# Dummy matmuls where attention has no filler left, and eight pairs of copies moved to ScalarE

### Which function is being tuned?

```python
q = (x @ Wq.T)   # 32 heads of 64
k = (x @ Wk.T); v = (x @ Wv.T)   # 8 heads of 64, each used by 4 query heads
scores = einsum("bqhd,bkhd->bhqk", q, k) / sqrt(64)      # causal, within a segment
attn = einsum("bhqk,bkhd->bqhd", softmax(scores), v) @ Wo.T
x = layernorm(x + attn)
h = fwht(x * SU_ug) / 64                                 # Walsh-Hadamard transform
up = h @ W_up.T * (Wscale_ug[:8192] * 64)
gate = h @ W_gate.T * (Wscale_ug[8192:] * 64)
f = fwht(silu(gate) * up * SU_dp) / 64
x = layernorm(x + f @ W_down.T * (Wscale_dp * 64))
```

### What does the change do?

`emit_filler` gets a third choice: when neither a Wq nor a Wo chunk is to be had and all 16 Wq tiles have been evacuated, it issues one dummy matmul, one row of weights by 64 columns against 512 columns of constants, into partitions 64 to 127 of the upper half of `pA`. Nobody reads the result. Further, the 16 copies of the second Hadamard step of the first half, `pB` to `b4`, are issued on ScalarE rather than VectorE, with the waits that go with them.

```diff
--- before.py
+++ after.py
@@ -493,9 +493,25 @@
         emit_loads()
         return True
 
+    dummy_st = {"armed": False}
+
+    def emit_dummy():
+        if len(q_evac) < 16:
+            return
+        if not dummy_st["armed"]:
+            P.wait("t", s_sc, q_evac[15])
+            dummy_st["armed"] = True
+        P.add("t", lambda t: t.matmul(
+            pA[64:128, 512:1024], onesblk[64:65, 0:64],
+            cst[64:65, 0:512], start=True, stop=True,
+            tile_position=(64, 64)))
+
     def emit_filler():
-        if not emit_wq_chunk():
-            emit_wo0_chunk()
+        if emit_wq_chunk():
+            return
+        if emit_wo0_chunk():
+            return
+        emit_dummy()
 
     def emit_norm_recips(pV, rpar):
         P.add("s", lambda s, _r=rpar, _p=pV: s.activation(
@@ -779,7 +795,7 @@
                 P.wait("t", s_pre, PRE_T)
                 P.wait("t", s_sc, z1ev0[15])
             else:
-                P.wait("t", s_ve, x1ev0[2 * (j - 1) + 1])
+                P.wait("t", s_sc, x1ev0[2 * (j - 1) + 1])
 
             def h16(t, _j=j):
                 i_ = None
@@ -790,10 +806,10 @@
                 return i_
             h16x0[j] = P.add("t", h16, s_pe)
             for uu in range(2):
-                P.wait("v", s_pe, h16x0[j])
-                x1ev0[2 * j + uu] = P.add("v", lambda v, _j=j, _uu=uu: v.tensor_copy(
+                P.wait("s", s_pe, h16x0[j])
+                x1ev0[2 * j + uu] = P.add("s", lambda s, _j=j, _uu=uu: s.copy(
                     out=b4[:, 2 * _j + _uu, 0:512],
-                    in_=pB[:, _uu * 512:(_uu + 1) * 512]), s_ve)
+                    in_=pB[:, _uu * 512:(_uu + 1) * 512]), s_sc)
             ph40["j"] = j + 1
             return True
         return False
@@ -966,7 +982,6 @@
         P.wait("t", *g_target[upl])
         if m == 0:
             P.wait("t", s_sc, X1_READY)
-            P.wait("t", s_ve, x1ev0[15])
         if m >= 2:
             P.wait("t", s_ve, hevac[m - 2])
```

### Where does the old version spend its time?

One profiled execution on the slowest core, in us unless ns is written; L12 is line 12 of the kernel. 1 busy time (PEld: TensorE's weight loads), 2 busy tenths in 40 slices (PEclk: granted clock), 3 DMA queues, 4 the chain that ended last, 5 costly groups with the idle time before them and its releaser, 6 DMA issues.

```text
span 2437.8 us, 23569 instructions; the slowest of 8 cores (2427.1 to 2437.8 us)
## 1 busy us (share of the span) xinstructions
PE 2006.5 (82%) x8816; PEld 835.7 (34%) x8816; DVE 479.6 (20%) x769; ACT 505.2 (21%) x441; POOL 177.8 (7%) x287
## 2 busy tenths in 40 slices
PE   3876667865548739999999999999995799999991
PEld 1322222221112204444444444444441344444440
DVE  0222222222242340111111111111113300000005
ACT  0034444444422021111111111111113200000000
POOL 1000001110000000000000000000000000000004
PEclk9989988975558959999999999999997999999995
DMA  8311222320005523555555555555556444444423
GB/s 125 61 28 34 35 35 44 61 35 1 0 9 101 98 65 66 95 90 92 87 95 92 99 95 88 94 87 95 90 100 200 128 77 71 77 72 76 72 49 138
DMA packets 60093, 186.35 MB, mean 76 GB/s; under 512 B 5552, under 2 KB 13872, under 8 KB 57936
## 3 DMA queue, kind: packets, MB, share of 16 engines
q0 software_dynamic: 37968, 134.51, 35.1%
q1 hardware_dynamic: 21152, 47.19, 5.4%
q10 hardware_dynamic: 864, 3.15, 0.3%
HBM read 289.85 MB, written 29.36 MB: 131 GB/s over the span
## 4 chain that ended last, share of the span: by engine, by line
PE 76%; DVE 9%; ACT 7%; DMA 3%; issue 3%; DVEq 0%; ACTq 0%; POOL 0%; SPq 0%; POOLq 0%
PE pS L994 18%; PE pA L978 9%; PE pA L1105 9%; PE pB L1105 9%; PE pB L978 9%; PE pA L396 4%; ACT esb L625 3%; PE pB L568 3%; PE pA L821 2%; PE pS L598 2%; PE pA L473 2%; DMA wring<-wk 1%; PE pA L332 1%; PE pS L946 1%; PE pB L332 1%
## 5 line engine op out<-in xcount | busy, mean ns | idle before, releaser
L994 PE MATMUL pS<-big,wring 128*128 128x512 bf16 x2048 | 452.5, 379 | 0.0
L994 PEld LDWEIGHTS pS<-big,wring 128*128 128x128 bf16 x2048 | 200.4, 98 | 241.6
L978 PE MATMUL pA<-big,wring 128*128 128x512 bf16 x1024 | 229.1, 382 | 1.8 <-ACT big L920 1.8
L978 PE MATMUL pB<-big,wring 128*128 128x512 bf16 x1024 | 226.2, 379 | 0.0
L1105 PE MATMUL pA<-big,wring 128*128 128x512 bf16 x1024 | 224.1, 381 | 2.5 <-ACT big L1073 2.5
L954 ACT CAST scrA<-pS 128x1024 bf16<-128x1024 f32 x64 | 64.8, 1012 | 760.7 <-PE pS L946 760.7
L1105 PE MATMUL pB<-big,wring 128*128 128x512 bf16 x1024 | 222.4, 379 | 0.0
L978 PEld LDWEIGHTS pA<-big,wring 128*128 128x128 bf16 x1024 | 100.8, 98 | 125.5 <-issue 6.6
L1105 PEld LDWEIGHTS pA<-big,wring 128*128 128x128 bf16 x1024 | 100.0, 98 | 126.2 <-issue 8.4
L978 PEld LDWEIGHTS pB<-big,wring 128*128 128x128 bf16 x1024 | 100.2, 98 | 120.8
L1105 PEld LDWEIGHTS pB<-big,wring 128*128 128x128 bf16 x1024 | 99.6, 98 | 122.2 <-issue 3.1
(11 more groups left out here) (152 smaller groups left out, 1363.1 us busy)
## 6 DMA issues: line engine op xcount, KB each, us to landing
wring<-wu POOLq DMA_DIRECT2D x64, 512.0 KB, 7.1
wring<-wg POOLq DMA_DIRECT2D x64, 512.0 KB, 6.4
wring<-wd POOLq DMA_DIRECT2D x64, 512.0 KB, 5.1
wring<-wo POOLq DMA_DIRECT2D x32, 512.0 KB, 5.3
zscratch<-scrA SPq DMA_DIRECT2D x32, 512.0 KB, 7.3
wring<-wq POOLq DMA_DIRECT2D x16, 512.0 KB, 5.2
scrA<-zscratch SPq DMA_DIRECT2D x8, 1024.0 KB, 4.7
scrB<-zscratch SPq DMA_DIRECT2D x8, 1024.0 KB, 5.6
```

What stands on the lines that cost most here:

```text
L978: i = t.matmul(_ps[:, nh * 512:(nh + 1) * 512], w3[:, k, :], b4[:, k, nh * 512:(nh + 1) * 512], start=(k == 0), stop=(k == 15))
L994: i = t.matmul(_ps[:, nh * 512:(nh + 1) * 512], w3[:, k, :], b4[:, k, nh * 512:(nh + 1) * 512], start=(k == 0), stop=(k == 15))
```

### What were the times without the change?

| what | us |
|---|---|
| time, median of 3 runs | 2440.57 |
| lowest of them | 2439.66 |
| profiled execution, its own time | 2439.33 |
| its span, slowest core (core 6) | 2437.8 |
| PE busy | 2006.5 (82% of the span) |
| DVE busy | 479.6 (20%) |
| ACT busy | 505.2 (21%) |
| granted TensorE clock, mean of core 6 | 0.905 |

### What did the forecast say?

Attention's last nine filler-free iterations were taken as a chain alternating between TensorE, exponentials and VectorE's normalisation. 8 us there plus 1 us from copies made 9 us less, taken as 8: 2433 us, range 2418 to 2450.

### Did it help?

The kernel now needs 0.89% more time.

The changed kernel is slower: 1.0089 times the kernel before, 95% interval 1.0076 to 1.0101. On the 2439.66 us of the first table that is 21.7 us. Its 10 runs have a median of 2460.1 us. (In some runs of either kernel one die is slower whatever the kernel; all ratios, and the medians under the experiments, leave such runs out, and without them the changed kernel took 2458.62 to 2462.07 us and the kernel before, run beside it, 2435.5 to 2440.57 us.)

A forecast was written before the change was run, and what follows sets the result against it.

The forecast's parts named there:

- full clock for a bit more than half of the time: Last nine iterations of attention's second half: 3 x 0.6 - 0.9 = 0.9 us gained per iteration, 8 us in nine.
- The dummies on the path: Of about ten dummies per iteration, two before the normalisation's broadcast and one before the next scores cost 0.65 to 1.3 us.
- price of 0.43 us: Estimated cost of one dummy at half clock, a quarter of four matmuls' 1.89 us; 0.21 us at full clock.
- those that fall into waits: Most of about ten dummies per iteration, taken to run while TensorE waits; only three were put on the path.
- The way to a slower kernel: One-row matmuls do not raise the clock, or waits drop it; three dummies cost 1.3 us in each of nine iterations, 2452 us.
- the 3 us wait for VectorE: TensorE's wait in each filler-free iteration, left nearly empty by the dummies, so full clock only a bit over half the time.
- full clock throughout: In the nine iterations, TensorE's share of about 6 us shrinks by 3 us; less 0.65 for dummies, 2.35 us each, 2419 us.
- The copies: Eight pairs go from VectorE (1.49 us) to ScalarE (1.26 us); TensorE waits for about four pairs, so 1 us gained.

### Why was the prediction wrong?

The main cause of the 0.89% loss: the dummies take TensorE's time in the order of its work, five of the ten per iteration where the next step waits for TensorE, and these matmuls of one row of constants give no clock in return. An iteration of attention without other filler grew from 19.05 to 21.31 us, and the last ten intervals between normalisations together by 19.7 us. With only those five left out it was 19.05 us again and the kernel at 0.9993 of the time before (0.9982 to 1.0004).

- **The clock.** The forecast took full clock for a bit more than half of the time, worth 1.8 us per iteration, and no row of it showed a one-row matmul raising the clock. This is the step that failed. TensorE was busier, 14.38 of 20 us instead of 10.56 on the same core, but the granted clock stayed at 0.50, the 1.2 GHz level, even through 9 us without a gap, and the brief rises of before (mean 0.57 from 528 to 680 us) went. With 128 rows of activations in place of one row of constants, in the same places, the mean clock was 0.71. So the profile's busy share is no measure of what raises the clock: a one-row matmul counts as busy for as long as a full one, about 0.63 us each at half clock. The Trainium skill, "TensorE: Matmul & The Clock Gate", section "Part 3: Packing small matmuls — row/col tiling", says that with few rows or columns most of the array sits idle; the equal durations agree with that, 0.63 us for one row and 0.64 us for 128, though no run here shows how much of the array works. Rows and values were changed together, so which of the two the clock answers to stays open; 128 columns instead of 64 gave no more (0.67).
- **The dummies on the path.** Three per iteration were counted, at 0.65 to 1.3 us. It is five, and 2.2 us: two ahead of the broadcast (+0.86 us), one ahead of the third scores (+0.56), and two around the second matmuls with V (+0.74). The forecast's price of 0.43 us was called a quarter of 1.89 us, which is 0.47, and on the path a dummy took 0.49 to 0.56 us; for the three that were counted this makes 1.42 instead of 1.3 us. The last two had been counted with those that fall into waits. By the rows of before they would just have fitted (an estimate: 2 x 0.56 = 1.12 us, where TensorE had waited 1.14 us). But with the rise of the clock gone the four matmuls between them took 1.92 us instead of 1.16, and TensorE became later than the exponential. Cut to a quarter of their length the ten dummies cost 0.5 us per iteration, and the kernel was at 1.0007.
- **The way to a slower kernel.** The forecast named it: no rise of the clock, dummies paid at half clock, 2452 us. The mechanism is the one that happened; its size, 12 us for nine iterations, was short of the measured 20, mostly by the two dummies missed (0.74 us per iteration). The forecast gave this way no chance of its own, and its range ended at 2450 us, below even the 2452 us of this way.
- **The waits.** The forecast had the 3 us wait for VectorE, ahead of the first matmuls with V, as what would limit the clock's gain. That a wait does so held, but it was another one: with 128-row dummies in the old places the clock was at half already in the wait for VectorE (2.40 us), and what took it down in each iteration was the wait of 3.2 us for the exponential, ahead of the second scores. In the kernel before, the waits of TensorE for the exponential came to 32.1 us in 16 waits from 528 to 680 us, and those for VectorE at this place to 23.7 us in 8 (core 6). With six dummies of 128 rows in each of the two long waits, and none on the path, the mean clock was 0.87, an iteration 16.93 us and the kernel 0.9928 of the time before (0.9902 to 0.9955). Number and kind of the dummies there were changed together; six of one row in the same waits were not tried. The Trainium skill, "TensorE: Matmul & The Clock Gate", section "HAM oscillation — how this bites in real kernels", describes a loop whose waits throttle TensorE again in each round; the run with dummies in the old places agrees with it. In the other the clock still fell once per iteration, behind idle stretches of only 1.25, 0.81 and 1.11 us. The forecast's estimate that full clock throughout is worth 3 us per iteration fits: 19.05 to 16.93 is 2.1 us, at a mean clock of 0.87.
- **The copies.** A gain of 1 us was forecast, at 1.26 instead of 1.49 us a pair. The pair took 1.26 us, each of four rounds got 0.25 us shorter, and with the copies alone the kernel was at 0.9984 (0.9972 to 0.9996). The mechanism was as forecast, and too small to see beside the rest; the trace shows 1 us of the 4 that the middle of this ratio stands for, and the other 3 stay open.

### What carries over to other kernels?

Work that only keeps an engine busy has a place in that engine's queue: put it directly behind the last instruction that anybody waits for, ahead of a wait long enough to hold it, and count what follows it at the lower clock. Test whether the dummy raises the granted clock before anything else is read from it; here one row of constants did not and 128 rows of activations did. Between steps of a chain where two engines are nearly even (exponential and matmuls here), an engine's idle time at the higher clock is no room for more work at the lower one: of 1.14 us of wait, 0.76 us went with the clock alone.

### What did the runs show of the hardware that was not expected?

- One-row matmuls did not merely fail to raise the clock; with them between the real ones its brief rises were gone: the mean was 0.57 before, 0.50 with ten dummies per iteration, and 0.57 again without the five on the path, and also with ten dummies of a quarter of the length.
- With 128-row dummies in both long waits the clock still fell once per iteration, in the iteration shown at 591 us, right behind idle stretches of only 1.25, 0.81 and 1.11 us between short groups of matmuls.
- The granted clock did not follow the busy share: 0.50 at 14.4 of 20 us busy with one-row dummies, 0.87 at 101.42 of 152 us (13.3 of 20) with 128-row dummies in the waits.
- ScalarE copied 128x512 from PSUM to bf16 in 0.63 us a piece (two in 1.26 us) where VectorE needed 0.75 us (two in 1.49 us), the pause between two included.
